# Moving the end of an output stage into the attention block, and experts in groups of sixteen, in a two-layer recurrent and attention kernel

### What is the reference?

```python
# x: 8 x 512 x 128 float32 (4096 tokens)
x0 = L0_attn_Z
xn = layernorm(x0)
s = mamba_block(xn)     # scan, out projection, rmsnorm, MLP(gelu), rmsnorm(mlp + Z_mam) * norm1
g = silu(moe0(xn))      # top-2 of 24 experts, 4 groups; layer_norm(out + xn) * ln_out_w + ln_out_b
x = x0 + s * g          # the product that ends layer 0
xn = layernorm(x)
s = attention(xn, gamma, w_qkv, w_out)   # 8 batches x 8 heads, 512 tokens, causal
g = silu(moe1(xn))      # top-2 of 128 experts, 32 places each, one 128x128 product per expert
out = x + s * g
```

### What was edited?

The output stage keeps its products, the combining and most of the centring. Behind them `OutputTail`, new, does in the attention's block what was left: the last squares and root, centring of tiles 24 to 31, weighing, gating, scaling of chunks 2 and 3, and the four products. The first-layer experts' rows lie in the first half of `xT`, and three weight rows and small vectors (`Kept`) in the place of `wo`, which is now loaded in the attention block. Batch 1's rows are scaled by GpSimd; batches 2 to 7 come two heads later, their statistics in the first heads. Layer 1's experts go sixteen at a time, three slots each.

```diff
@@ mamba_output_stage, ScalarE's and VectorE's ends
             beside.centre(act, 16, 24)
-            squares_of_sum(B - 1)
-            roots(slice(NT * 3 // 4, NT))
-            beside.centre(act, 24, 32)
-            for c in range(beside.CHUNKS):
-                beside.gate(act, c)
...
-            scale_chunk(2)
-            beside.weigh_on_vector(dve, 6)
-            scale_chunk(3)
-            beside.weigh_on_vector(dve, 7)
-            dve.wait_ge(beside.x_in, 16)
-            for c in range(beside.CHUNKS):
-                beside.product(dve, c)
@@ Moe0Output.pool
-        for q in range(2 * self.CHUNKS - 2):
+        for q in range(2):
             self.weigh_on_pool(pool, q)
@@ OutputTail (new)
+    def last_squares(self, act):
+        nc, kept = self.nc, self.kept
+        for t in range(NT - TB, NT):
+            ins = nc.scalar.activation(self.sq[:, t % TB, :], self.s_rows[:, t, :], ACT.Square,
+                                       accum_out=kept.acc[:, t:t + 1])
+        ins.then_inc(self.a_chain, 1)
+        act.wait_ge(self.a_chain, 1)
+        t = slice(NT * 3 // 4, NT)
+        nc.scalar.activation(kept.root[:, t], kept.acc[:, t], ACT.Sqrt, scale=1.0 / D,
+                             bias=kept.eps[:, 0:1]).then_inc(self.root_ready, 1)
...
+    def gate(self, act, c):
+        if c == self.CHUNKS - 1:
+            act.wait_ge(self.weighted_late, 2)
+        elif c:
+            act.wait_ge(self.weighted, 2 * c)
+        rows = self.o[:, 8 * c:8 * c + 8, :]
+        self.nc.scalar.activation(rows, rows, ACT.Silu).then_inc(self.g_ready, 1)
@@ attention_stage, TensorE
             turn_rows(1)
-            score(1)
             for k in range(4, NH):
                 value(k)
             route(1)
+            score(1)
             for n in range(NI):
                 turn(n)
                 yield
                 if n + 2 < NI:
                     score(n + 2)
-                if n + 2 < B:
-                    turn_rows(n + 2)
+                b = n - INPUT + 2
+                if 2 <= b < B:
+                    turn_rows(b)
...
@@ attention_stage, ScalarE
-            roots(0, tiles(0))
+            tail.gate(act, 0)
+            tail.last_squares(act)
+            tail.centre(act)
+            roots(0, FIRST)
             copy_fold(0)
             scale_rows(0)
             copy_fold(1)
+            tail.gate(act, 1)
+            tail.gate(act, 2)
             copy_rows(0)
             copy_fold(2)
             for n in range(3):
                 copy_query(n)
             copy_fold(3)
-            roots(1, REST)
+            tail.gate(act, 3)
             for k in range(4):
                 copy_value(k)
-            scale_rows(1)
             copy_rows(1)
-            exps(0)
             for k in range(4, NH):
                 copy_value(k)
+            exps(0)
             exps(1)
@@ attention_stage, VectorE
-            statistics(0, TB)
-            variances(tiles(0))
-            statistics(TB, 3 * TB)
-            factors(0, tiles(0))
-            statistics(3 * TB, NT)
-            variances(REST)
+            tail.scale(dve, link, 2)
+            tail.product(dve, link, 0)
+            statistics(0, 2 * TB)
+            variances(FIRST)
+            tail.scale(dve, link, 3)
+            factors(0, FIRST)
+            tail.weigh_on_vector(dve, link, 6)
+            tail.weigh_on_vector(dve, link, 7)
+            tail.product(dve, link, 1)
+            tail.product(dve, link, 2)
             take_logits(0)
             maxima(0)
-            factors(1, REST)
+            tail.product(dve, link, 3)
+            take_logits(1)
             maxima(1)
             for n in range(NI):
...
+                if n < INPUT - 1:
+                    statistics((2 * n + 2) * TB, (2 * n + 4) * TB)
+                if n == INPUT - 2:
+                    variances(REST)
...
+                if n == INPUT - 1:
+                    factors(1, REST)
@@ attention_stage, GpSimd
+            for q in range(2, 6):
+                tail.weigh_on_pool(pool, q)
+            pool.wait_ge(scale_ready, 1)
+            for t in range(TB, 2 * TB):
+                ins = nc.gpsimd.tensor_scalar(xn_rows[:, t, :], x_rows[:, t, :], scaled[:, 0, t:t + 1],
+                                              scaled[:, 1, t:t + 1], ALU.mult, ALU.add)
+            ins.then_inc(xa_ready_1, 1)
@@ Moe1
-    NP = E1 // (2 * EG)
+    NP = E1 // (4 * EG)
-    LEAD_STEP = 4
-    COUNT_SLOT, TABLE_SLOT, EXPERT_SLOT = 22, 40, 52
-    EXP_STEP, SILU_STEP = 26, 117
+    LEAD_STEP = 5
+    COUNT_SLOT, TABLE_SLOT, EXPERT_SLOT = 24, 42, 54
+    EXPERT_STEPS = 3 * NP
+    EXP_STEP, SILU_STEP = 28, 111
-    TABLE_STEP, COMBINE_STEP, FINAL_STEP = 49, 92, 121
+    TABLE_STEP, COMBINE_STEP, FINAL_STEP = 51, 86, 115
...
@@ Moe1.vector, the final products (the last one alone waits for the last head)
             yield
+            if b == B - 2:
+                yield from [None] * (2 * B * NH - self.FINAL_STEP - B + 1)
```

More of the change, by code:

```diff
@@ L721, in mamba_output_stage @@
         acc = s.sb("acc", [P, NT])
-        eps = s.sb("eps", [P, 1])
+        eps = kept.eps
         root = s.sb("root", [P, NT])
@@ L812, in _, with squares @@
             link = Chain(act, a_chain)
-            def squares(v, b):
+            def squares(v, b, acc):
                 for t in range(b * TB, (b + 1) * TB):
@@ L840, in squares_of_sum @@
                 act.wait_ge(m_used, b + 1)
-                squares(s_rows, b)
+                squares(s_rows, b, kept.acc)
             act.wait_ge(eps_set, 1)
@@ L845, in _ @@
                 act.wait_ge(o_used, b + 1)
-                squares(z, b)
-                roots(tiles(b))
+                squares(z, b, acc)
+                roots(tiles(b), root, acc)
             act.wait_ge(beside.norm_in, 16 * len(beside.norm_weights))
@@ L857, in _ @@
                     beside.roots(act, 0)
-                    roots(slice(0, NT // 2))
+                    roots(slice(0, NT // 2), kept.root, kept.acc)
                 if b == MIDDLE + 1:
@@ L862, in _ @@
             beside.roots(act, 1)
-            roots(slice(NT // 2, NT * 3 // 4))
+            roots(slice(NT // 2, NT * 3 // 4), kept.root, kept.acc)
             beside.centre(act, 8, 16)
@@ L947, with __init__ @@
     pass
+class Kept:
+    def __init__(self, part, eps):
+        kept = Arena(part)
+        self.eps = eps
+        self.acc = kept.sb("acc", [P, NT])
+        self.root = kept.sb("root", [P, NT])
+        self.rstd = kept.sb("rstd", [P, NT])
+        self.nm = kept.sb("nm", [P, NT])
+        self.norm1 = kept.sb("norm1", [P, D])
+        self.ln_w = kept.sb("ln_w", [P, D])
+        self.ln_b = kept.sb("ln_b", [P, D])
 GT_BATCHES = 3
@@ L1602, in __init__ @@
         self.weighted = s.sem("weighted")
-        self.weighted_late = s.sem("weighted_late")
-        self.g_ready = s.sem("g_ready")
+        self.kept_in = s.sem("kept_in")
         self.folds_in = s.sem("folds_in")
-        self.s_ready = self.projected = None
+        self.projected = None
         self.linked = 0
@@ L1625, in sync @@
         sp.wait_ge(self.projected, B)
+        for dst, src in self.kept_loads:
+            sp.dma_start(dst, src).then_inc(self.kept_in, 16)
         for dst, src in self.folds:
@@ L1628, in sync @@
         sp.wait_ge(self.x_in, 16)
+        sp.wait_ge(self.kept_in, 16 * len(self.kept_loads))
         sp.wait_ge(self.folds_in, 16 * len(self.folds))
@@ L1678, in centre @@
                                       bias=self.nm[:, t:t + 1]).then_inc(self.centred, 1)
[L1680 to L1695, removed]
     def link(self, dve, ins):
@@ L1735, in combine, with __init__, centre, weigh_on_pool @@
             self.link(dve, ins)
-    def product(self, dve, c):
+class OutputTail:
+    CHUNKS = NT // 8
+    def __init__(self, nc, ctx, kept, o_rows, scratch, s_rows, x_rows):
+        self.nc, self.kept, self.o, self.s_rows, self.x_rows = nc, kept, o_rows, s_rows, x_rows
+        self.sq = scratch[:, NT - TB:NT, :]
+        s = Scope(nc, ctx, "ot")
+        self.a_chain = s.sem("a_chain")
+        self.root_ready = s.sem("root_ready")
+        self.centred = s.sem("centred")
+        self.p_chain = s.sem("p_chain")
+        self.weighted = s.sem("weighted")
+        self.weighted_late = s.sem("weighted_late")
+        self.g_ready = s.sem("g_ready")
+        self.s_ready = s.sem("s_ready")
+    def last_squares(self, act):
[8 more added lines that the diff above has]
+                             bias=kept.eps[:, 0:1]).then_inc(self.root_ready, 1)
+    def centre(self, act):
+        for t in range(NT - 8, NT):
+            self.nc.scalar.activation(self.o[:, t, :], self.o[:, t, :], ACT.Identity, scale=self.kept.rstd[:, t:t + 1],
+                                      bias=self.kept.nm[:, t:t + 1]).then_inc(self.centred, 1)
+    def gate(self, act, c):
[5 more added lines that the diff above has]
+        self.nc.scalar.activation(rows, rows, ACT.Silu).then_inc(self.g_ready, 1)
```

(137 more changed lines are left out.)

46 lines of the change are left out of this document (22 added, 24 removed).

### What did one profiled run look like?

The page is one execution under the profiler, slowest core; times in us unless marked ns, Lnnn a source line. Parts: engine busy times, 40 slices in busy tenths (PEclk is TensorE's granted clock), DMA queues, the critical chain, the costliest instruction groups (busy, mean ns, idle before and its releaser), DMA issues. The chain is left out here.

```text
span 1466.6 us, 21490 instructions
## 1 busy us (share of the span) xinstructions
PE 1274.7 (87%) x7266; PEld 886.1 (60%) x7272; DVE 1222.4 (83%) x2475; ACT 859.8 (59%) x2072; POOL 664.2 (45%) x628
## 2 busy tenths in 40 slices
PE   6977888897888866899898895699989999999996
PEld 5543444453433434788887774377666767777775
DVE  5678999998999999999997778668898755557887
ACT  5357757665797885556654658565455444544462
POOL 0018555604489955664651776336640122234600
PEclk9997999999988887899999898799999999999998
DMA  7003555545244422454553710100002033311301
GB/s 230 1 19 83 144 137 138 143 120 159 80 123 128 132 83 70 120 157 127 149 143 77 249 51 15 46 23 1 1 2 58 8 91 92 89 36 35 49 10 58
DMA packets 75747, 127.50 MB, mean 87 GB/s; under 512 B 11486, under 2 KB 38334, under 8 KB 75030
## 3 DMA queue, kind: packets, MB, share of 16 engines
q1 hardware_dynamic: 56182, 75.24, 17.2%
q0 software_dynamic: 19456, 50.88, 13.2%
HBM read 85.71 MB, written 40.37 MB: 86 GB/s over the span
## 5 line engine op out<-in xcount | busy, mean ns | idle before, releaser
L672 DVE TENSOR_TENSOR_SCAN sc_st<-sc_dA,sc_st 128x1024 f32<-128x1024 f32 x128 | 287.1, 2284 | 0.0
L2130 DVE COPY at_pT<-at_p_t 128x512 f32<-128x512 f32 (+1 forms) x192 | 109.1, 599 | 119.3 <-PE at_p_t L1921 119.1
L1270 POOL DMA_INDIRECT g_state<-xn_scratch,moe_tab x96 | 119.6, 1246 | 176.0 <-POOLq L99 104.1
L444 ACT ACTIVATE sc_dA<-sc_dt,g_state 128x511 f32<-128x511 f32 x256 | 169.0, 709 | 7.1 <-DVE sc_st L672 5.3
L650 DVE TENSOR_TENSOR sc_st<-sc_st,sc_p_bc 128x1024 f32<-128x1024 f32 x128 | 155.3, 1214 | 15.4 <-PE sc_p_bc L501 15.3
L1310 POOL DMA_INDIRECT g_state<-r_scratch,moe_tab x96 | 120.8, 1258 | 86.1 <-PE e_bank L1409 58.8
L640 DVE TENSOR_TENSOR sc_st<-sc_u,sc_p_bc 128x1024 f32<-128x1024 f32 x128 | 154.7, 1209 | 4.8 <-PE sc_p_y L532 4.5
L1901 PE MATMUL at_p_s<-g_xT,at_qT 128*128 128x512 f32 (+3 forms) x512 | 150.7, 437 | 0.0
L501 PE MATMUL sc_p_bc<-sc_bc,mamba_sel 96*128 96x512 bf16 x256 | 104.4, 409 | 51.3 <-DVE sc_st L640 49.4
L2016 ACT ACTIVATE at_pr<-at_pr,at_nmx 128x512 f32<-128x512 f32 (+3 forms) x256 | 140.1, 552 | 14.1 <-DVE at_nmx L2094 14.0
L532 PEld LDWEIGHTS sc_p_y<-g_ident,sc_st 128*128 128x128 f32 x1024 | 125.0, 146 | 28.8 <-issue 15.8
(11 more groups left out here) (306 smaller groups left out, 2754.8 us busy)
## 6 DMA issues: line engine op xcount, KB each, us to landing
y_scratch<-g_state SPq DMA_DIRECT2D x24, 768.0 KB, 5.3
g_state<-W SPq DMA_DIRECT2D x48, 256.0 KB, 5.5
r_scratch<-g_state SPq DMA_DIRECT2D x16, 512.0 KB, 3.7
y_scratch<-g_state SPq DMA_DIRECT2D x24, 192.0 KB, 2.7
xn_scratch<-g_state SPq DMA_DIRECT2D x16, 256.0 KB, 2.8
g_state<-x SPq DMA_DIRECT2D x4, 512.0 KB, 7.3
g_state<-xn_scratch SPq DMA_DIRECT2D x8, 256.0 KB, 5.8
g_state<-x SPq DMA_DIRECT2D x1, 2048.0 KB, 13.1
```

Of the source, the lines that this page charges most:

```text
L444: ins = nc.scalar.activation(dA[:, m % 4, j, 1:L], dt[:, b % 2, h, 1:L], ACT.Exp, scale=negA[:, h, 2 * q + j:2 * q + j + 1])
L672: nc.vector.tensor_tensor_scan(st[:, m % RS, :, :].rearrange("p a b -> p (a b)"), dA[:, m % 4, :, :].rearrange("p a b -> p (a b)"), st[:, ...
L1270: nc.gpsimd.indirect_dma_start(out=self.xg[:, e % 4, h, :], out_offset=None, in_=self.xn_rows, in_offset=bass.IndirectOffsetOnAxis(ap=r.ta ...
L2130: v.tensor_copy(pT[:, n % 2, part, 0:cols], p_t[:, PT_BANK[part], 0:cols]).then_inc(pT_ready, 1)
```

### How long did it take before?

| | us |
|---|---|
| median of three runs | 1464.99 (1463.92 to 1466.81) |
| the profiled execution | 1468.39 |
| its span | 1466.6 |
| PE busy | 1274.7 (87%) |
| DVE busy | 1222.4 (83%) |
| ACT busy | 859.8 (59%) |
| POOL busy | 664.2 (45%) |
| mean granted clock of TensorE | 0.939 |

### What was expected?

The prediction took the kernel, where the change acts, as bound by a chain of hand-overs, not throughput. Gains of 9 + 0.7 + 5 less 4 given back made 10.7 us, so 1454 us, range 1445 to 1464.

### Did it help?

The edit hardly moved the run time (-0.24%).

The kernel became faster by a quarter of a per cent: 1462.41 us median of 20 runs (1459.19 to 1465.63) against 1466.10 (1461.42 to 1471.38) in the same sessions, ratio 0.9976 with a 95% interval of 0.9967 to 0.9986. That is 3.7 us where 10.7 was forecast.

The account below looks back on a forecast made before the run.

Parts of the forecast that it names:

- ScalarE's list sets the hand-over, 17.5 us: Stage hand-over: from the attention block's opening, ScalarE's work up to the first copy of turned rows takes 17.5 us.
- 3 us of waits for VectorE: Hand-over: some 3 us of waits for VectorE's factors, counted within ScalarE's 17.5 us.
- 9 us forecast up to that copy: Hand-over: first copy of turned rows ends near 926.8 us instead of 935.8, 9 us gained.
- 9.0 was forecast: Hand-over: the new attention block opens at about 909.3 us, after the output stage's products end at 900.3.
- a ring of waits of 27 us in place of 17.5: Hand-over, strongest counter-case: ScalarE, VectorE and GpSimd wait in turn; nothing gained, 1468 us; 0.07 for slower overall.
- Turning the second rows before the values, 0.7 us: Attention's start: saves TensorE's 2.2 us wait, but the exponentials need a table load; 0.7 us gained.
- TensorE's clock not yet at full speed after the wait, 2 us: After the hand-over wait: TensorE's clock not yet at full speed gives back 2 us.
- Statistics in the first heads and table loads, 2 us: First three heads: statistics moved there and two extra table loads give back about 2 us.
- Experts in groups of sixteen: nothing directly: Experts' heads: same TensorE work, with TensorE busy in all of 122 us; no direct gain.
- Combining and final products leave the last heads, 5 us: Last heads: expert slots end earlier, so combining and final products leave these heads; 5 us gained.
- the final products might only move the stall to earlier heads: Tail, part of the counter-case: finals only shift the stall to earlier heads; 1468 us; 0.07 for slower overall.

### Why the forecast had the right sign and missed the size

**The main cause: VectorE waited for GpSimd.** The kernel gained 3.7 us and not 10.7 mainly for this reason. The change moved VectorE's scaling of `s_rows` into the attention's block, where it runs beside GpSimd's weighing, and with it the norm weight row moved from a PSUM bank to SBUF. Eight scalings took 10.37 us in place of 2.16, 1.3 us each, which is the length of one of GpSimd's instructions. With the row back in PSUM and nothing else changed they took 2.16 again, and the kernel 1457.3 us against the change's 1462.4 (ratios to the kernel before 0.9940 and 0.9976). With the row in SBUF and GpSimd held back they took 2.19. With the row in SBUF in the kernel before, eight of its scalings took 6.51 for 2.16. The Trainium skill, SBUF — State Buffer, section "Who interferes with whom", says this: "A DVE instruction with two SBUF inputs contends with a GpSimd instruction that reads SBUF". The trace agrees, with 10.37 us against 2.19 for the same instructions.

**"ScalarE's list sets the hand-over, 17.5 us": wrong, and the step that failed.** The forecast walked ScalarE's list of work and put only 3 us of waits for VectorE on it. The first turned rows were copied 25.1 us behind the block's start. VectorE led all the way to the row factors (925.3 us); ScalarE had ended its centring at 914.7 and waited 7.3 us. ScalarE's later part is real: row scaling, a table load, two gates and the copy took the remaining 6.0 us. So 9 us forecast up to that copy became 2.6, measured from the last output product on (35.5 before, 32.9 after); the block itself opened 7.8 us behind that product, where 9.0 was forecast. With the norm row back in PSUM the copy came 20.2 us behind the block's start, so the slow scalings made almost 5 of the 7.6 us that 17.5 was short; a part of the rest is GpSimd again, as it then met VectorE's products. The forecast had named a ring of waits of 27 us in place of 17.5 as its strongest way to the other side, and 25.1 is close to it. The trace of before held the warning. There, while GpSimd weighed, one multiply-and-add with its operands in SBUF (`e_o` and `e_yk`) took 1.05 us for the usual 0.35, and the one just ahead, which read a PSUM bank, 0.33, most of it beside the same GpSimd instruction:

```profile
890.31 0.33 DVE L1716 SCALAR_TENSOR_TENSOR e_o<-e_yk,moe_wk,e_bank 128x128 f32<-128x128 f32 x1
890.32 1.26 POOL L1657 TENSOR_TENSOR e_o<-e_o,moe_ln_out_b 128x512 f32<-128x512 f32 x1
890.68 1.05 DVE L1720 SCALAR_TENSOR_TENSOR e_o<-e_yk,moe_wk,e_o 128x128 f32<-128x128 f32 x1
```

**"Turning the second rows before the values, 0.7 us": right in sign.** From the first copy to the turning of head 0's probabilities it was 19.3 us for 18.6 before. The slow clock of the next paragraph took 1.8 us of that (0.96 and 0.87 on the queries), so the rest of the stretch became 1.1 us shorter. What of it the new order gave was not isolated.

**"TensorE's clock not yet at full speed after the wait, 2 us": held.** TensorE had 12.3 us with nothing to do ahead of the turned rows, and from 927 to 936 us the granted clock was 0.56, close to the lower of its two levels (1.2 GHz). The first three queries took 2.08 + 2.75 us for 1.12 + 1.88 in the kernel before, whose clock was 1.00 at that point, and the turning 1.12 for 0.66. The sum is 2.3 us. The size is no constant of this place: the same instructions lost 2.9 us with the norm row in PSUM and 3.1 with the statistics moved.

**"Statistics in the first heads and table loads, 2 us": mis-sized.** VectorE had time to spare in a head, but the statistics stood between the copies of the turned probabilities and the next row maxima, and what needed those waited. Heads 0 to 2 took 8.52, 8.75 and 8.00 us. With the statistics alone taken out of them they took 7.20, the first four heads 3.2 us less, and the kernel 1458.6 us (ratio 0.9950). So the statistics alone cost 3.2 us where 2 had been put for them and two table loads. Those loads stayed in the same heads in that run, and TensorE waited 0.4 us there at most.

**"Experts in groups of sixteen: nothing directly": right.** TensorE was busy for 120.3 of 121 us there, and heads 26 to 41 took 121.95 us for 122.66.

**"Combining and final products leave the last heads, 5 us": right at the end, a third in sum.** From head 55 to the end it was 62.27 us for 63.93, 1.7 less. The end itself, from head 60 on, gained nearly what was forecast: 27.1 us for 31.8, 4.6 less. But heads 56 to 59, which now follow the gate and hold the final products, took 28.8 us for 25.8: TensorE waited 0.92 us for ScalarE's exponentials in the first of them, and 0.54 us for VectorE's copies in each of the other three. The forecast had named that the final products might only move the stall to earlier heads, and had put nothing for it in its sum. The clock still fell, one head later: the last weighted sum took 4.10 us, where before the last two had taken 4.61 and 3.84.

**What came unforecast.** Heads 10 to 26 took 4.3 us less. TensorE waited 9.5 us in this stretch before and 6.5 after, and 2.0 of these 3.0 us are a single wait. In the kernel before, one of VectorE's 128x1024 routing instructions with two operands in SBUF started with one of GpSimd's and took 2.98 us, where its twin without GpSimd took 1.23, and the copies that TensorE needed stood behind it:

```profile
1080.38 1.91 POOL L2305 TENSOR_TENSOR f_R<-f_mh,g_iota 128x1024 bf16<-128x1024 bf16 x1
1080.39 2.98 DVE L2482 TENSOR_TENSOR f_mh<-g_iota,f_hi_e 128x1024 bf16<-128x1024 f32 x1
1084.03 0.44 PE L1921 MATMUL at_p_t<-g_ident,at_pr 128*128 128x128 f32 x2 [3.09 <-DVE at_pT L2130]
```

That head, head 14, took 11.75 us. In the kernel after, the same instruction met GpSimd only in part:

```profile
1082.71 2.13 DVE L2583 TENSOR_TENSOR f_mh<-g_iota,f_hi_e 128x1024 bf16<-128x1024 f32 x1
```

It took 2.13 us, TensorE's wait for the copies was 1.10, and the head with that wait took 9.76. The 0.85 us that this instruction gained were not planned: that part is luck. The rest of the 4.3 fits routing work that now overlaps heads in which TensorE has rows to turn and is the longer one anyway; that comes from the head lengths only and wasn't isolated.

With the norm row in PSUM and the statistics ahead of the heads, both together, the kernel took 1453.45 us (0.9915), next to the 1454 forecast. That it comes so near is in part luck, as the unforecast 4.3 us in the middle make up for the 3.3 that the last heads fell short. By the ratios the change is worth 3.5 us (0.0024 of 1465.7) and both edits on top of it 8.9, against 7.2 us that were missing; by positions in the traces the two edits gave 4.2 and 3.2 us.

### What carries over to other kernels?

When work is moved beside GpSimd, write down for each of VectorE's instructions where its operands lie: one small row kept in a PSUM bank was worth 5 us here, and dropping it looked like mere bookkeeping. Durations from the old place hold only if the neighbours there were busy in the same way. Spare time of an engine is usable only in the slot where it waits: in the heads the statistics cost 3.2 us over four heads; ahead of them, where VectorE had waited 5.2 us, they cost TensorE nothing that shows.

### What did the runs show of the hardware?

- It is not only two-operand instructions that meet GpSimd. A TENSOR_SCALAR over eight columns with one SBUF operand took 1.25 us beside GpSimd's weighing, with the norm row in PSUM and with GpSimd held back, against 0.17 without it; both times it ended with GpSimd's instruction. Its neighbour of the same size, which started 0.08 us earlier, took 0.17 in these runs too. Statistics (1.64 us for eight) and scaling with one operand in PSUM (2.16 us) weren't touched.
- The loss goes both ways: when VectorE's 1024-element products met GpSimd, they went from 1.2 to 2.15 us, and GpSimd's instruction beside them from 1.27 to 2.13. The ends read like turns taken: VectorE at 913.89, GpSimd at 915.01, VectorE at 916.09, 1.1 us apart. What GpSimd does matters: beside its row scaling (TENSOR_SCALAR, 128x128) the same products took 1.28 to 1.36 us.
- Holding GpSimd back moved the loss more than it removed it here: with GpSimd started behind the first chunk, that chunk won 8.2 us, the second lost 3.1, the products 2.0 and the TENSOR_SCALAR 1.1.
- How far the lower clock reached into the same TensorE work differed between these kernels: the first three queries took 4.8 us in the changed kernel, 5.5 with the norm row in PSUM, 5.7 with the statistics moved, and 3.0 in the kernel before, whose granted clock was 1.00 there.
